# Attention logits as 32-row tiles of the PE array, with full-array filler products between them

## The diff under test

The keys are kept once (`k_rows`, `kd_rows`), without zeros, in all four 32-row groups. Each logit product takes only its head's 32 rows of both operands and writes a PSUM bank of its own. A max job outside the opening has one pair of banks (0 and 1) in place of two pairs, and each of its two heads is waited for, reduced and freed by itself. Exponentials read two banks of 256 columns. Fillers are added: two of 512 columns ahead of every job of the opening, and one of 256 columns ahead of each pair of logit products of a step; two runs of fillers ahead of attention go from 16 and 7 to 24 and 5.

```diff
-        kd_blk = sba("kd_blk", [P, GH, HALF], F32R)
+        kd_rows = sba("kd_rows", [P, HALF], F32R)
         q_rows = sba("q_rows", [P, NG, TOK], F32R)
-        with ExitStack() as early:
-            gain = early.enter_context(nc.sbuf_tensor("gain", [P, 3, CHUNK], F32))
-            q_nat = early.enter_context(nc.sbuf_tensor("q_nat", [P, NT, D], F32))
-            q_a = early.enter_context(nc.sbuf_tensor("q_a", [P, HALF], F32R))
-            pick_p = early.enter_context(nc.sbuf_tensor("pick_p", [P, NT, P], BF16))
-            q_x = early.enter_context(nc.sbuf_tensor("q_x", [P, HALF], F32))
-        k_blk = sba("k_blk", [P, GH, TOK], F32R)
+        gain = sba("gain", [P, 3, CHUNK])
+        q_nat = sba("q_nat", [P, NT, D])
+        q_a = sba("q_a", [P, HALF], F32R)
+        pick_p = sba("pick_p", [P, NT, P], BF16)
+        q_x = sba("q_x", [P, HALF])
+        k_rows = sba("k_rows", [P, TOK], F32R)
...
-            return m % (4 if m in jobs_at(T, -1) else 2)
+            return m % 4 if m in jobs_at(T, -1) else 0
+
+        def banks_of(T, m):
+
+            return 2 if T <= 4 and max_jobs(T)[m][1] is not None else 1
+
+        def banks_used(T, m):
+
+            return sum(banks_of(T, k) for k in range(m))
...
-            pool.memset(kd_blk[:].bitcast(F32), 0.0)
...
-                        pool.memset(k_blk[:].bitcast(F32)[:, :, 0:T * P], 0.0).then_inc(s_kz, 1)
...
-                        act.wait_ge(s_p1d, rises_before(T, m) + 1)
-                        w = (2 if T <= 4 else 1) * T * P // 2
-                        b = (2 * place_of(T, m) + 1) * HALF
-                        act.activation(rise[:, place_of(T, m), 0:w], ps[:, b:b + w], ACT.Relu).then_inc(s_p1r, 1)
+                        act.wait_ge(s_p1, banks_used(T, m) + banks_of(T, m))
+                        hk = T * P // 2
+                        if T <= 4:
+                            d = bank(2 * place_of(T, m), 2).rearrange("p (h k) -> p h k", h=2)[:, :, hk:2 * hk]
+                            act.activation(rise[:, place_of(T, m), 0:2 * hk].rearrange("p (h k) -> p h k", h=2), d,
+                                           ACT.Relu).then_inc(s_p1r, 1)
+                        else:
+                            b = (2 * place_of(T, m) + 1) * HALF
+                            act.activation(rise[:, place_of(T, m), 0:hk], ps[:, b:b + hk], ACT.Relu).then_inc(s_p1r, 1)
...
-                                act.activation(probs[:, u % 2, b * HB:(b + 1) * HB, :], bank(4 + n % 2), ACT.Exp,
+                                lg = bank(2 + 2 * (n % 2), 2).rearrange("p (h l) -> p h l", h=2)[:, :, 0:W]
+                                act.activation(probs[:, u % 2, b * HB:(b + 1) * HB, :], lg, ACT.Exp,
                                                scale=SCALE).then_inc(s_ex, 1)
...
-                    for j in range(GH):
-                        r = slice(RS * j, RS * (j + 1))
-                        dve.scalar_tensor_tensor(out=k_blk[r, j, c], in0=ps[r, b:b + P], scalar=k_low[r, 0:1],
-                                                 in1=k_a[r, t % 2, :].bitcast(F32), op0=ALU.mult, op1=ALU.add)
+                    dve.scalar_tensor_tensor(out=k_rows[:, c], in0=ps[:, b:b + P], scalar=k_low[:, 0:1],
+                                             in1=k_a[:, t % 2, :].bitcast(F32), op0=ALU.mult, op1=ALU.add)
...
-                for j in range(GH):
-                    r = slice(RS * j, RS * (j + 1))
-                    last = dve.scalar_tensor_tensor(out=kd_blk[r, j, 0:hk], in0=ps[r, 0:hk], scalar=k_low[r, 0:1],
-                                                    in1=kd_a[r, 0:hk].bitcast(F32), op0=ALU.mult, op1=ALU.add)
-                last.then_inc(s_kdb, 1)
+                dve.scalar_tensor_tensor(out=kd_rows[:, 0:hk], in0=ps[:, 0:hk], scalar=k_low[:, 0:1],
+                                         in1=kd_a[:, 0:hk].bitcast(F32), op0=ALU.mult, op1=ALU.add).then_inc(s_kdb, 1)
...
-                    dve.wait_ge(s_p1, m + 1)
+                    done, place = banks_used(T, m), place_of(T, m)
                     if unit is not None and by_rise(T, m):
+                        dve.wait_ge(s_p1, done + banks_of(T, m))
                         dve.wait_ge(s_p1r, rises_before(T, m) + 1)
                         g, j0, j1 = heads_of(T, unit)
                         for j in range(j0, j1):
-                            b, k = 2 * place_of(T, m) * HALF + (j - j0) * hk, slice((j - j0) * hk, (j - j0 + 1) * hk)
-                            last = dve.tensor_tensor_reduce(out=rise[:, place_of(T, m), k], in0=ps[:, b:b + hk],
-                                                            in1=rise[:, place_of(T, m), k], scale=1.0, scalar=LOWEST,
-                                                            op0=ALU.add, op1=ALU.max,
-                                                            accum_out=mx[:, i, NG * j + g:NG * j + g + 1])
-                        last.then_inc(s_p1u, 1)
+                            b, k = (2 * place + j - j0) * HALF, slice((j - j0) * hk, (j - j0 + 1) * hk)
+                            dve.tensor_tensor_reduce(out=rise[:, place, k], in0=ps[:, b:b + hk],
+                                                     in1=rise[:, place, k], scale=1.0, scalar=LOWEST,
+                                                     op0=ALU.add, op1=ALU.max,
+                                                     accum_out=mx[:, i, NG * j + g:NG * j + g + 1]).then_inc(s_p1u, 1)
                     elif unit is not None:
                         g, j0, j1 = heads_of(T, unit)
-                        if hu == 2:
-                            sc = bank(2 * place_of(T, m), 2).rearrange("p (h k) -> p h k", h=2)[:, :, 0:T * P]
-                            to = mx[:, i, :].rearrange("p (j g) -> p j g", j=GH)[:, j0:j1, g]
-                        else:
-                            sc, to = bank(2 * place_of(T, m), 2), mx[:, i, NG * j0 + g:NG * j0 + g + 1]
-                        dve.tensor_reduce(to, sc, AX.X, ALU.max).then_inc(s_p1u, 1)
+                        for j in range(j0, j1):
+                            dve.wait_ge(s_p1, done + j - j0 + 1)
+                            b = (2 * place + j - j0) * HALF
+                            dve.tensor_reduce(mx[:, i, NG * j + g:NG * j + g + 1], ps[:, b:b + T * P], AX.X, ALU.max
+                                              ).then_inc(s_p1u, 1)
                     else:
+                        dve.wait_ge(s_p1, done + 1)
                         c = slice(i * P, (i + 1) * P)
-                        mt = ps[0:H, 2 * place_of(T, m) * HALF:2 * place_of(T, m) * HALF + P]
+                        mt = ps[0:H, 2 * place * HALF:2 * place * HALF + P]
...
-            def keep_clock(b, n, some):
+            def keep_clock(b, n, some, wide=4):
 
                 for _ in range(n):
-                    pe.matmul(bank(b), some[:], some[:].unsqueeze(1).broadcast_to([P, 4, P]), start=True, stop=True)
+                    pe.matmul(ps[:, b * HALF:b * HALF + wide * P], some[:],
+                              some[:].unsqueeze(1).broadcast_to([P, wide, P]), start=True, stop=True)
...
-            keep_clock(3, 16, all_b)
+            keep_clock(3, 24, all_b)
             index_row(NT - 1)
-            keep_clock(3, 7, all_b)
+            keep_clock(3, 5, all_b)
...
+                opening = len(jobs_at(T, -1))
+
+                def bank_free(m, second):
+
                     if m < opening:
                         if m >= 4:
-                            pe.wait_ge(s_p1u, m - 3)
-                    else:
-                        pe.wait_ge(s_p1u, max(opening, m - 1))
+                            pe.wait_ge(s_p1u, banks_used(T, m - 3))
+                        return
+                    if m == opening:
+                        pe.wait_ge(s_p1u, banks_used(T, opening))
+                        return
+                    before = m - 1
+                    while second and before > opening and banks_of(T, before) == 1:
+                        before -= 1
+                    both = second or T > 4
+                    pe.wait_ge(s_p1u, banks_used(T, before) + (banks_of(T, before) if both else 1))
+
+                def max_job(m):
+
+                    i, unit = jobs[m]
+                    b = 2 * place_of(T, m)
+                    bank_free(m, False)
+                    if m < opening:
+                        keep_clock(b, 2, all_b)
                     if unit is None:
 
-                        pe.wait_ge(s_p1u, m if m == len(jobs) - 1 else m - 1)
-                        pe.transpose(ps[0:H, 2 * place_of(T, m) * HALF:2 * place_of(T, m) * HALF + P], mx[:, i, :], ident[:]
-                                     ).then_inc(s_p1, 1)
+                        pe.wait_ge(s_p1u, banks_used(T, m if m == len(jobs) - 1 else m - 1))
+                        pe.transpose(ps[0:H, b * HALF:b * HALF + P], mx[:, i, :], ident[:]).then_inc(s_p1, 1)
                         return
                     g, j0, j1 = heads_of(T, unit)
```

(76 more changed lines are left out.)

## The computation

```python
qp = jnp.einsum('bld,ed->ble', q, Wq)
scores = jnp.einsum('bld,bmd->blm', qp, kv)
idx = jnp.argmax(scores, axis=-1)
mem = jnp.take_along_axis(kv, idx[..., None], axis=1)
mkv = jnp.einsum('bld,ed->ble', mem, Wkv)
mk, mv = jnp.split(mkv, 2, axis=-1)
logits = jnp.einsum('bhld,bmd->bhlm', qh, mk) * scale
attn = jax.nn.softmax(logits, axis=-1)
out = jnp.einsum('bhlm,bmd->bhld', attn, mv)
...
x = x + jnp.tanh(g_xattn[0]) * _L0_xattn_ref(_layernorm(x, axis=-1), ctx_1024, ...)
x = x + jnp.tanh(g_ffn[0]) * _L0_ffn_ref(_layernorm(x, axis=-1), ...)
```

## Baseline

| | |
|---|---|
| median of 3 runs | 352.98 us (352.26 to 354.74) |
| the profiled execution's own time | 354.74 us |
| its span in the profile | 353.0 us |
| TensorE matmul busy | 307.9 us (87%) |
| VectorE busy | 207.5 us (59%) |
| ScalarE busy | 157.7 us (45%) |
| the chain that ended last | PE 68%, DVE 15%, issue 7%, ACT 4% |

### Its profile

The page is one execution under the profiler, slowest core; times in us unless marked ns, Lnnn a source line. Parts: engine busy times, 40 slices in busy tenths (PEclk is TensorE's granted clock), DMA queues, the critical chain, the costliest instruction groups (busy, mean ns, idle before and its releaser), DMA issues.

```text
span 353.0 us, 5278 instructions
## 1 busy us (share of the span) xinstructions
PE 307.9 (87%) x1803; PEld 216.8 (61%) x1803; DVE 207.5 (59%) x659; ACT 157.7 (45%) x334; POOL 80.8 (23%) x163
## 2 busy tenths in 40 slices
PE   0688999999999596879999999998889999878994
PEld 0487898898887243446666666554435547447993
DVE  4277688888988778896778877220110102815434
ACT  1265645555455102564665675876314011025640
POOL 3971316444464504000000000100032000073000
PEclk9999999999999987898999999999999896889999
DMA  7994000000000000000000000100001000021002
GB/s 228 386 349 116 15 4 15 15 18 3 12 15 18 16 0 23 3 4 0 3 5 0 6 1 3 34 0 2 0 6 32 0 0 2 1 45 32 1 2 59
DMA packets 11162, 12.96 MB, mean 37 GB/s; under 512 B 1256, under 2 KB 7978, under 8 KB 11130
## 3 DMA queue, kind: packets, MB, share of 16 engines
q1 hardware_dynamic: 9924, 10.51, 9.2%
q0 software_dynamic: 800, 1.90, 2.2%
q10 hardware_dynamic: 406, 0.16, 0.2%
HBM read 11.39 MB, written 1.05 MB: 35 GB/s over the span
## 4 chain that ended last, share of the span: by engine, by line
PE 68%; DVE 15%; issue 7%; ACT 4%; DMA 3%; POOL 1%; DVEq 0%; POOLq 0%; ACTq 0%
PE ps L1300 8%; PE ps L1405 7%; PE ps L1349 7%; PE ps L1251 6%; PE ps L1253 5%; PE ps L1252 5%; PE ps L1381 5%; PE ps L1511 3%; PE ps L1454 3%; PE ps L1517 2%; PE ps L1540 2%; PE ps L1295 2%; DVE kv_nat L979 2%; PE ps L1232 2%; PE ps L1165 1%
## 5 line engine op out<-in xcount | busy, mean ns | idle before, releaser
L724 ACT ACTIVATE kv_nat<-ps 128x512 f32<-128x512 f32 x96 | 52.2, 596 | 26.4 <-PE ps L1405 26.1
L1251 PE MATMUL ps<-shared,q_hi 128*128 128x400 f32 (+1 forms) x128 | 47.7, 372 | 4.4 <-DVE best L847 4.1
L636 ACT ACTIVATE gain<-ps 128x400 f32<-128x400 f32 (+1 forms) x64 | 32.3, 505 | 33.9 <-PE ps L1253 33.3
L1253 PE MATMUL ps<-shared,q_lo 128*128 128x400 f32 (+1 forms) x128 | 44.2, 346 | 0.0
L1252 PE MATMUL ps<-shared,q_hi 128*128 128x400 f32 (+1 forms) x128 | 44.1, 345 | 0.0
L847 DVE CUSTOM_DVE_ANT_0 kv_nat<-ps,gain 128x400 f32<-128x400 f32 (+1 forms) x64 | 35.1, 569 | 14.4 <-ACT gain L636 9.0
L991 DVE TENSOR_REDUCE mx<-ps 128x2 f32<-128x768 f32 x42 | 38.9, 954 | 6.8 <-PE ps L1381 6.0
L1405 PE MATMUL ps<-q_rows,k_blk 128*128 128x256 f32 x192 | 35.2, 300 | 0.0
L1405 PEld LDWEIGHTS ps<-q_rows,k_blk 128*128 128x128 f32 x192 | 28.7, 192 | 5.3 <-ACT kv_nat L724 4.6
L1349 PE MATMUL ps<-kv_nat,v_ext 128*32 128x256 f32 x384 | 31.1, 396 | 0.2 <-ACT kv_nat L724 0.2
L1251 PEld LDWEIGHTS ps<-shared,q_hi 128*128 128x128 f32 x128 | 24.0, 188 | 10.6 <-DVE best L847 9.4
(11 more groups left out here) (269 smaller groups left out, 525.5 us busy)
## 6 DMA issues: line engine op xcount, KB each, us to landing
kv_nat<-in_ctx_dram SPq DMA_DIRECT2D x5, 640.0 KB, 9.1
ew_sb<-in_L_ffn_eW_dram SPq DMA_DIRECT2D x1, 2048.0 KB, 12.5
rw_sb<-in_L_ffn_rW_dram SPq DMA_DIRECT2D x1, 1024.0 KB, 7.6
x_sb<-in_x_dram SPq DMA_DIRECT2D x2, 256.0 KB, 3.7
xn_rows<-xn SPq DMA_DIRECT2D x2, 256.0 KB, 2.3
out_dram<-fin SPq DMA_DIRECT2D x4, 128.0 KB, 1.9
rw_sb<-in_L_ffn_rW_dram SPq DMA_DIRECT2D x1, 256.0 KB, 6.9
routed<-xn_rows,tok_row POOLq DMA_INDIRECT x10, 2.9
```

The lines of the kernel that those rows point to most:

```text
L636: act.activation(gain[:, m % 3, 0:end - start], ps[:, b:b + end - start], ACT.Relu).then_inc(s_rl, 1)
L724: act.activation(probs[:, u % 2, b * HB:(b + 1) * HB, :], bank(4 + n % 2), ACT.Exp, scale=SCALE).then_inc(s_ex, 1)
L1251: pe.matmul(o, q_h, hi, start=True, stop=False)
L1253: pe.matmul(o, q_l, hi, start=False, stop=True).then_inc(done, 1)
```

## Forecast, written ahead of the run

The prediction took TensorE as the limit in steps with max jobs, with VectorE idling on bank refills, and VectorE setting the opening's jobs before the change, TensorE after. Sum: 353 + 3 + 3.5 - 1.6 = 358 us, range 349 to 368.

## Measured

The edit cost 25.8% of the run time.

The changed kernel took 444.57 us (441.68 to 447.81, 10 runs) against 353.00 us (351.81 to 357.66, 10 runs): ratio 1.258, 95% interval 1.253 to 1.263, or 91.6 us more. The forecast was 358 us, 349 to 368.

The account below looks back on a forecast made before the run.

Parts of the forecast that it names:

- tiles of different row groups run side by side and take half: Steps: four logit products take half of 0.58 us, fillers give most back; about 0.17 us TensorE saved per max job.
- two fillers and four tiles are 0.7 us a job in the opening, 3.5 us in all: Opening: fillers 0.44 us plus four 192-column tiles at least 0.25, against VectorE's 0.55 us a job; some 24 jobs.
- refilling one bank per head adds 3 us to the steps with max jobs: Steps with max jobs: TensorE refills a bank only once read, so VectorE idles in most steps; 65 us become 68.
- 42 jobs at 0.15 us on top of 48.5: Steps with max jobs: split reduces pay their fixed part twice, bringing VectorE from 48.5 us to about 56.
- the last 15 steps stay the same within 1 us: Last 15 attention steps: time unchanged within 1 us.
- 1.6 us are gained ahead of the opening: Ahead of the opening: key evictions in one instruction instead of four, about 0.9 us, and two fillers fewer, about 0.7.
- the 0.7 us for two fillers fewer: Index stage, ahead of the opening: two fillers fewer on the path gain about 0.7 us.

## Review

### Why the prediction was wrong

**The main cause: TensorE ran at half clock.** With logit products on 32 rows, its granted clock was 0.51 on average over the 163 us of the attention steps, against 0.98 before, although it was busy all the time. With the same order, banks, waits and fillers but products on all 128 rows, the clock was 1.00 and the kernel took 378.9 us in place of 444.6: 66 us of the 92. The prediction took every duration at full clock and had no term for the clock. That is the step that failed: it cited fillers whose only purpose is the clock and never asked what the clock would be. The value products, which the change doesn't touch, went from 0.57 to 1.01 us a step.

The Trainium skill (TensorE: Matmul & The Clock Gate, "What's actually happening") says that the clock is set by how busy the array has been of late. With busy read as the profile's busy time, the trace here disagrees: TensorE shows 163.07 us busy in 163.43 us at 0.51.

**How much of the 66 us is the clock itself.** With two fillers of 512 columns ahead of each pair of tiles in place of one of 256, the steps with max jobs ran at both levels in one execution, 4.4 us a step at 0.5 and 3.2 us at 1.0. With three of 512, six times the filler columns of the change, the clock held (0.99) and the steps took 159 us, no more than the change's 163. The third filler ahead of each of the two pairs cost 0.43 us a step where no max job stands (2.86 against 2.43 us), 0.215 us each. Taking off the columns that this kernel has beyond the change's (240 fillers' worth, 52 us) leaves an estimated 107 us of steps for the changed kernel at full clock: about 56 us of the 80 that the steps gained are the clock. The estimate counts a filler at its full price everywhere; in the steps with max jobs the two more cost 0.38 us (3.48 against 3.10 us a step, with 2.6 products of max jobs a step in both), and at that price the clock's share is 52 us. These are estimates from one execution of each kernel. Of the 7 us that the part behind the steps gained, the clock explains at most 3 us in the first 6 us, which still ran at 0.5; the mean clock of the whole part was 0.90 against 0.93 before, and the rest isn't shown.

**That tiles of different row groups run side by side and take half was half right.** They do run side by side: six tiles of 1792 columns took 0.83 us at half clock, where the columns one after another are an estimated 1.49 us. But the fillers stand between the pairs, and going from full-array to 32-row products and back costs: a filler and its pair took 0.52 us with tiles and 0.37 us with full rows, both at full clock, although the tiles' columns overlap. The halving was lost there, and more: 0.15 us x 96 pairs = 14 us, against some 7 us that side-by-side max jobs give back at best (0.16 us x 42), both estimates. The Trainium skill (TensorEngine Tiling (Array Packing), "Key Properties") says that changing the tiling mode drains TensorE. The 0.15 us are in line with it; no run here separates such a drain from another cost.

**That two fillers and four tiles are 0.7 us a job in the opening, 3.5 us in all, was right in kind and too small.** A job took 0.94 us in place of 0.55, and the opening 23.4 us in place of 15.4: plus 8.0. By their starts the two fillers had 0.54 us of it and the four tiles 0.40, where the prediction had 0.44 and 0.25. Most of the 8.0 is the fillers on TensorE's path: with full rows in the same banks the opening took 22.5 us with them and 16.2 without, so 6.3 us. The tiles with their changes of mode added 0.9 and the banks 0.8.

**That refilling one bank per head adds 3 us to the steps with max jobs had the mechanism and a quarter of the size.** With full rows, the changed kernel's banks and waits and no fillers, at the same mean clock in the steps as before (0.98), the kernel took 364.9 us against 353.1, and the steps 96.1 us against 83.9: 12 us. VectorE's reduces grew as said, two of 552 ns in place of one of 954, 0.15 us a job; some overlap, so its busy time for them rose by 4 us (38.9 to 43.0). (The prediction's 42 jobs at 0.15 us on top of 48.5 are 55 us, not its 56, which changes nothing.) What grew is the wait for VectorE at the max jobs, 27.2 us in place of 8.9 over weight loads and matmuls together. TensorE issues in one order, so each such wait also holds the logit and value products behind it. The run changed the banks, the waits per head and the split of the reduces together, so how the 12 us divide among them isn't shown. The fillers of the steps added only some 4 us to that at full clock (100.0 against 96.1).

**That the last 15 steps stay the same within 1 us failed for the clock:** with no max job a step took 3.1 us on average at half clock, against 1.5 us before. Of the 3.1, fillers, pairs and values are 2.7 (0.66, 1.02 and 1.01).

**That 1.6 us are gained ahead of the opening held in its sum:** it starts 1.4 us earlier. Its parts didn't: with the key blocks zeroed and written in four pieces again, and the two fillers still left out, the first product of the opening came at 144.6 and 144.8 us against 144.6 before (in the kernels with tiles at 140.3 to 143.2). So the 0.7 us for two fillers fewer doesn't show, and the gain came with the keys written once, where the prediction had 0.9 us. That the sum fits is in part luck.

So the 93.4 us between the two profiled spans are roughly: opening 8 less 1.4 ahead of it; bank plan and fillers at full clock 16 in the steps; clock 52 to 56 and mode changes less overlap 7 to 11, together the 63 us by which the steps are longer with tiles than with full rows (163.4 against 100.0); and 7 behind the steps. How the 63 divide rests on the estimates above. What stays open is what exactly lets the clock rise or fall with tiles: with two 512-column fillers a pair it was 0.5 for 60 us of steps and then 1.0 for 95. In the opening, where each job has two of them ahead of four tiles, it was 1.00, and 0.61 without them.

### What to carry to other kernels

A TensorE that is busy in every slice can still run at half speed, so look at the granted clock beside the busy share, and before trading full-array products for row tiles ask what else keeps the clock up. Tiles of different row groups saved time only where several stood together, and no kernel with tiles here was faster than the one before (the fastest took 392.7 us); a full-array filler between each pair both breaks the group and adds two mode changes. Where two engines hand banks to each other, freeing half the buffer earlier isn't a second buffer: with in-order issue each new wait also delays everything behind it.

### What the runs showed of the hardware that I had not expected

- With row tiles and one 256-column filler a pair the granted clock was 0.51 over 163 us of unbroken TensorE work; the same schedule on 128 rows, three quarters of them zeros, had 1.00.
- Steps of the same instructions ran at either level in one execution, 0.5 to about 231 us and 1.0 after it.
- A change between full-array and 32-row products cost about 0.15 us per filler and pair at full clock, net of the columns saved (0.52 against 0.37 us).
- Full-array products on padded keys without the fillers of the opening and the steps had a mean clock of 0.98 in the steps, as the kernel before, so at full rows the fillers of the steps were not needed.
